# Expert rows gathered in quarters and turned by VectorE's 32x32 block transposes instead of TensorE

## The chip, the cores and the metric

One core of a Trainium2 chip. TensorE (PE) multiplies, PEld loads its weights, VectorE (DVE) and ScalarE (ACT) do elementwise work, GpSimd (POOL) issues the indirect gathers, SyncE (SP) most other DMAs. The metric is the time of one execution in microseconds, the median of three runs.

## The reference

A per-sample linear map, then a mixture of experts with a shared expert, and a residual. All float32.

```python
w = weights[subjects]; xc = einsum('bct,bcd->bdt', x, w)     # 64 samples -> 4096 tokens of 512
xf = xc.reshape(-1, 512); probs = softmax(xf @ gate_w.T)      # 8 experts
top_p, top_i = top_k(probs, 2)
h = silu(xf @ fc1[e].T) * (xf @ fc2[e].T)                     # F = 352 per expert
out_e = h @ proj[e].T;  y = sum over the two experts of top_p * out_e
shared = silu(xf @ s1.T) * (xf @ s2.T) @ sp.T                 # F = 1408
x + (y + sigmoid(xf @ shared_gate.T) * shared)
```

## The kernel before

Every float32 product is made of three fp32r products: an operand a is split into `a_hi` (a rounded) and `a_lo` (a - a_hi), and `product` issues hi*hi, hi*lo and lo*hi into one PSUM bank. So each operand is rounded once (`_hi`, mostly ScalarE) and subtracted once (`_lo`, VectorE).

The program has three stages. Until about 347 us: the map, the logits, a part of the shared expert and the routing (the functions `slot_table`, `tile_experts`, `slot_tokens`). From there to about 800 us: the experts. After that: the rest of the shared expert, with the experts' rows gathered back (`late_...`).

In the expert stage the 8192 (token, expert) choices lie in 71 rows of 128 tokens, sorted by expert. Rows form 29 tiles: W is two rows (256 tokens), S one, Q four. Their order (the constant `KINDS`) is ten W, seven pairs of an S and a Q, three lone Q, two W. S and Q are done together by `single_and_quad`, the others by `expert_up_stage` and `expert_down` on TensorE and `tile_step` on VectorE and ScalarE.

A row's way: `gather_row` on GpSimd fetches 128 token rows of 512 floats from `xf_dram` by `token_of` into one of four buffers `rows`; it waits until the row four back is turned (`ex.t_done`). TensorE turns it with four 128x128 transposes (`transpose_row`, L957) into PSUM bank `bank_t[row % 2]`. These do not stand in a block: `turning` and `small` slip one after each matmul of the tile before (`expert_down`, `single_up`). ScalarE rounds the bank to `x_hi` (`split_row`), VectorE subtracts to `x_lo` (`rest_row`, L1810). Then the tile's up products (L980, L1116) can start.

A tile's work, all for chunks 2, 0, 1 of the hidden width (96, 128, 128): up products into `bank_h`; ScalarE's gate `g_sb` (L1475); VectorE's product `h_sb` (L1802), its rounding `h_hi` (L1804, a CAST) and `h_lo` (L1806) in `hidden`; down products into `bank_o`, chunks 2 and 0 first, chunk 1 after; ScalarE copies the result to `res`. In between, the next tile's weights are split: `w_hi` and `wp_hi` by ScalarE (seven pieces, L1318), `w_lo` and `wp_lo` by VectorE (L1948, L1951). Each engine's queue is in program order, so the place of a step in `tile_step` decides what stands behind it.

In this text "chunk 0" of a tile is the first one done (hidden 96), "chunk 1" and "chunk 2" the next.

## Time and profile before

| | us |
|---|---|
| median of 3 runs | 1236.31 (1236.27 to 1237.17) |
| span of the profiled execution | 1236.6 |
| expert stage, first to last up product | about 347.6 to 800 |
| one W tile | 13.24 |
| one pair S+Q | 32.57 |
| one lone Q | 25.67 |

The profiled execution's own time is given by its span. "x8" behind a group is the number of instructions in it, "<-" in brackets names what ended the idle time ahead of an instruction. TensorE's clock is granted in full (9 tenths or more) in all 40 slices.

### The profile page before, as it was taken

How to read it: one execution, taken by the hardware profiler on the slowest of the kernel's cores; microseconds unless marked ns; L12 is line 12 of the kernel's file. 1: busy time of each engine (PE TensorE's matmuls, PEld its weight loads, DVE VectorE, ACT ScalarE, POOL GpSimd, SP SyncE). 2: the span in 40 equal slices, each digit the busy share in tenths (PEclk: the TensorE clock that was granted, in tenths of full speed). 3: DMA queues.
4: the chain of work that ended last, by engine and by line, in shares of the span. 5: the costliest groups of instructions: out<-in, count | busy, mean ns of one | idle time of the engine just before them, and what ended most of it. 6: DMA issues, size and time to landing. Idle time of an engine off the chain costs nothing.

```text
span 1236.6 us, 17462 instructions
## 1 busy us (share of the span) xinstructions
PE 1226.4 (99%) x6182; PEld 1024.2 (83%) x6182; DVE 847.7 (69%) x1373; ACT 471.4 (38%) x776; POOL 280.6 (23%) x386
## 2 busy tenths in 40 slices
PE   9999999999999999999999999999999999999998
PEld 7888788888899998888888888888878888788887
DVE  5554545787687777666666656677788787777865
ACT  5323332311156666555555544541232232123121
POOL 3577777000111112111111111005012200400200
PEclk9999999999999999999999999999999999999999
DMA  9698977222576777666666675279759658866552
GB/s 331 210 332 285 354 282 270 74 97 102 212 255 226 248 257 249 214 211 204 207 212 207 210 264 172 93 259 355 243 178 328 222 161 287 280 185 209 186 169 94
DMA packets 111684, 276.32 MB, mean 223 GB/s; under 512 B 11794, under 2 KB 11922, under 8 KB 106994
## 3 DMA queue, kind: packets, MB, share of 16 engines
q1 hardware_dynamic: 61410, 153.20, 35.0%
q10 hardware_dynamic: 35808, 64.63, 15.8%
q0 software_dynamic: 14384, 57.42, 13.9%
q8 instruction: 48, 0.79, 0.3%
q14 instruction: 34, 0.28, 0.1%
HBM read 206.53 MB, written 68.68 MB: 223 GB/s over the span
## 4 chain that ended last, share of the span: by engine, by line
PE 86%; DVE 1%; issue 1%; ACT 1%; POOL 0%; POOLq 0%; DVEq 0%; ACTq 0%
PE bank_h L980 36%; PE bank_o L980 21%; PE bank_h L1234 12%; PE bank_t L1234 9%; PE bank_t L957 2%; PE bank_h L1116 2%; PE bank_t L980 0%; PE bank_o L898 0%; PE bank_t L1080 0%; PE bank_t L888 0%; PE bank_h L1186 0%; DVE rawp L2060 0%; POOL raw L778 0%; DVE h_sb L1989 0%; POOLq L815 0%
## 5 line engine op out<-in xcount | busy, mean ns | idle before, releaser
L980 PE MATMUL bank_h<-x_hi,w_hi 128*128 128x512 f32 (+1 forms) x704 | 254.9, 362 | 0.2
L980 PE MATMUL bank_h<-x_hi,w_lo 128*128 128x512 f32 (+1 forms) x704 | 247.5, 352 | 0.0
L980 PE MATMUL bank_h<-x_lo,w_hi 128*128 128x512 f32 (+1 forms) x704 | 247.1, 351 | 0.0
L980 PE MATMUL bank_o<-wp_hi,h_hi 128*128 128x512 f32 (+1 forms) x433 | 176.1, 407 | 1.9 <-DVE res L2125 1.3
L846 POOL DMA_INDIRECT rows<-xf_rows,token_of x71 | 69.3, 977 | 478.6 <-PE bank_t L957 360.6
L980 PE MATMUL bank_o<-wp_lo,h_hi 128*128 128x512 f32 (+1 forms) x433 | 174.4, 403 | 0.0
L980 PE MATMUL bank_o<-wp_hi,h_lo 128*128 128x512 f32 (+1 forms) x433 | 173.7, 401 | 0.0
L980 PEld LDWEIGHTS bank_h<-x_hi,w_lo 128*128 128x128 f32 x704 | 133.2, 189 | 18.5
L980 PEld LDWEIGHTS bank_h<-x_hi,w_hi 128*128 128x128 f32 x704 | 133.4, 189 | 16.4 <-DVE x_lo L1810 1.1
L980 PEld LDWEIGHTS bank_h<-x_lo,w_hi 128*128 128x128 f32 x704 | 133.6, 190 | 14.9
L1948 DVE TENSOR_TENSOR w_lo<-raw,w_hi 128x640 fp32r<-128x640 f32 (+1 forms) x116 | 93.3, 834 | 23.8 <-ACT w_hi L1318 23.8
L1318 ACT ACTIVATE w_hi<-raw 128x704 fp32r<-128x704 f32 (+1 forms) x127 | 98.3, 812 | 3.7 <-DMA rawp<-ewp 3.3
L980 PEld LDWEIGHTS bank_o<-wp_hi,h_hi 128*128 128x128 f32 (+1 forms) x433 | 81.5, 188 | 20.7 <-DVE res L2125 2.2
L980 PEld LDWEIGHTS bank_o<-wp_hi,h_lo 128*128 128x128 f32 (+1 forms) x433 | 81.4, 188 | 18.7
L980 PEld LDWEIGHTS bank_o<-wp_lo,h_hi 128*128 128x128 f32 (+1 forms) x433 | 81.6, 189 | 17.9
L857 POOL DMA_INDIRECT rows<-slot_rows,slot_of x32 | 33.7, 1053 | 269.3 <-DVE res L2060 182.4
L1802 DVE TENSOR_TENSOR h_sb<-bank_h,g_sb 128x512 f32<-128x512 f32 (+1 forms) x76 | 45.8, 603 | 49.3 <-ACT g_sb L1475 28.4
L957 PE MATMUL bank_t<-cst,rows 128*128 128x128 f32 x284 | 76.2, 272 | 0.0
L1234 PE MATMUL bank_h<-w_hi,x_lo 128*128 128x512 f32 x224 | 74.4, 390 | 0.8 <-DVE raw L2085 0.8
L1475 ACT ACTIVATE g_sb<-bank_h 128x256 f32<-128x256 f32 (+3 forms) x66 | 31.7, 480 | 112.4 <-PE bank_h L980 78.3
L1318 ACT ACTIVATE h_hi<-raw 128x512 fp32r<-128x512 f32 x56 | 35.4, 633 | 92.2 <-DVE raw L2096 57.4
L1386 ACT ACTIVATE g_sb<-bank_h 128x512 f32<-128x512 f32 x32 | 19.1, 597 | 133.9 <-PE bank_h L980 126.2
(269 smaller groups left out, 2455.9 us busy)
## 6 DMA issues: line engine op xcount, KB each, us to landing
raw<-ew SPq DMA_DIRECT2D x29, 1408.0 KB
w_early<-late_up ACTq DMA_DIRECT2D x81, 256.0 KB
slot_rows<-res SPq DMA_DIRECT2D x32, 512.0 KB, 3.3
rawp<-ewp SPq DMA_DIRECT2D x29, 512.0 KB
x_hi<-late_up ACTq DMA_DIRECT2D x54, 256.0 KB
x_lo<-late_up ACTq DMA_DIRECT2D x54, 256.0 KB
late_up<-raw POOLq DMA_DIRECT2D x7, 1792.0 KB, 7.1
xt_in<-xf_transposed SPq DMA_DIRECT2D x11, 1024.0 KB, 7.8
```

Of the source, the lines that this page charges most:

```text
L846: pool.indirect_dma_start(rows[:, row % 4, :], None, xf_dram, bass.IndirectOffsetOnAxis(token_of[:, HALF_OF[row]:HALF_OF[row] + 1].bitcast ...
L857: pool.indirect_dma_start(picks[u][:, k, :], None, slot_dram, bass.IndirectOffsetOnAxis(slot_of[:, k, t:t + 1].bitcast(U32), 0),).then_inc ...
L957: m = pe.transpose(bank_t[row % 2][:, k * P:(k + 1) * P], rows[:, row % 4, k * P:(k + 1) * P], ident)
L980: mm = pe.matmul(dst, a, m, start=(first and i == 0), stop=(last and i == 2))
L1116: m = pe.matmul(bank, w12_hi[:, hi + FOLD_AT:hi + E_HI], x[part], start=(k == 0 and part == 0), stop=(k == KC - 1 and part == 1))
L1234: m = pe.matmul(bank[:, :], halves[w][:, k, :], x2[x][:, k, :], start=(first and k == 0 and i == 0), stop=(k == 1 and i == 2), skip_group_ ...
L1318: copy = lambda o, i: nc.scalar.activation(o, i, ACT.Copy)
L1386: nc.scalar.activation(g_sb[:, (j % 2) * BN:(j % 2 + 1) * BN], bank_h[2 * (j % 2)][:, :], ACT.Silu).then_inc(f.g_ready, 1)
L1475: m = nc.scalar.activation(g_sb[0:fn, hidden_at(i, at)], gate[0:fn, :], ACT.Silu)
L1802: nc.vector.tensor_tensor(source, up, gate, ALU.mult).then_inc(f.h_mul, 1)
L1948: nc.vector.tensor_tensor(lo, raw, hi, ALU.subtract).then_inc(ex.w_lo, 2 if single and k == KC - 1 else 1)
```

## The change

Three things. A token's row of 512 floats is gathered as four pieces of 128 floats, the numbers of which (4 x token + quadrant) are made by four small matmuls (`spread_tokens`), so that the 32 partitions of a group hold pieces of 32 tokens, and the 16 block transposes of a 32x32 grid, side by side, give columns of all 128 tokens. VectorE turns each row by one STREAM_TRANSPOSE (`turn_row`), and the experts' up weights are laid out to match (`ew12` on the host). In W tiles other than the first and the last, `h_hi` is rounded by ScalarE (`expert_round`) and VectorE's `h_lo` becomes a step of its own (`hidden_rest`). Two halves of `x_hi`, `x_lo` are now used in turn by W tiles, and the single's operands lie elsewhere.

```diff
@@ gpsimd
-            pool.wait_ge(routing_done, 1)
+            pool.wait_ge(pieces_known, 1)
+            xf_pieces = xf_dram.rearrange("t (q c) -> (t q) c", q=QUADRANTS)
             def gather_row(row):
                 at_least(pool, ex.t_done, row - 3)
-                pool.indirect_dma_start(rows[:, row % 4, :], None, xf_dram,
-                                        bass.IndirectOffsetOnAxis(token_of[:, HALF_OF[row]:HALF_OF[row] + 1].bitcast(U32), 0),
-                                        ).then_inc(ex.rows_loaded[row % 4], 16)
+                half = HALF_OF[row]
+                for g in range(QUADRANTS):
+                    pool.indirect_dma_start(rows[:, row % 4, g * P:(g + 1) * P], None, xf_pieces,
+                                            bass.IndirectOffsetOnAxis(piece_of[:, g, half:half + 1].bitcast(U32), 0),
+                                            ).then_inc(ex.rows_loaded[row % 4], 16)
@@ tensor
-            def transpose_row(row, ks=range(KC)):
...
-                    m = pe.transpose(bank_t[row % 2][:, k * P:(k + 1) * P], rows[:, row % 4, k * P:(k + 1) * P], ident)
...
-            def first_turns():
+            def spread_tokens():
                 pe.wait_ge(routing_done, 1)
-                for row in range(2):
-                    transpose_row(row)
+                for g in range(QUADRANTS):
+                    m = pe.matmul(bank_t[1][:, g * HALVES:(g + 1) * HALVES],
+                                  spread_w[:, g * P:(g + 1) * P], tok_f, start=True, stop=True)
+                m.then_inc(tokens_spread, 1)
...
-            shared_step(0, BLOCKS - 1, at({0: table(6), 1: table(7)}), at({1: [first_turns]}))
+            shared_step(0, BLOCKS - 1, at({0: table(6), 1: table(7), 2: [spread_tokens]}))
@@ scalar
+            def expert_round(i, at):
+                j = ORDER[at]
+                fn, n = FCH[j][1], ROWS[KINDS[i]] * P
+                act.wait_ge(ex.h_mul, 3 * i + at + 1)
+                copy(h_hi[0:fn, j, 0:n], h_sb[0:fn, hidden_at(i, at)]).then_inc(ex.h_hi, 1)
...
                     if not first:
                         expert_gate(i, at)
-                for row in turned_early(i):
+                    if at == 0:
+                        for row in beside:
+                            split_row(row)
+                    if rounded_by_act(i):
+                        expert_round(i, at)
+                for row in turned_early(i)[len(beside):]:
                     split_row(row)
@@ vector
+            def row_pieces():
+                dve.wait_ge(tokens_spread, 1)
+                link(nc.vector.tensor_scalar(piece_f, bank_t[1][:, 0:QUADRANTS * HALVES], float(QUADRANTS), const("quad"),
+                                             ALU.mult, ALU.add))
+                nc.vector.tensor_copy(piece_of[:, :, :].rearrange("p g h -> p (g h)"), piece_f).then_inc(pieces_known, 1)
...
+            def turn_row(row):
+                dve.wait_ge(ex.rows_loaded[row % 4], 16 * QUADRANTS * (row // 4 + 1))
+                at_least(dve, ex.x_lo, row - 1)
+                nc.vector.transpose(bank_t[row % 2][:, :], rows[:, row % 4, :]).then_inc(ex.t_done, 1)
...
-            hiddens(0, BLOCKS - 1, between=steps_of({0: lambda: (tile_experts(), slot_tokens())}))
+            hiddens(0, BLOCKS - 1, between=steps_of({0: lambda: (tile_experts(), slot_tokens()), 2: row_pieces}))
...
+                if rounded_by_act(i):
+                    dve.wait_ge(ex.g_ready, 3 * i + at + 1)
+                    nc.vector.tensor_tensor(h_sb[0:fn, c], up[0:fn, :], g_sb[0:fn, c], ALU.mult).then_inc(ex.h_mul, 1)
+                else:
+                    hidden(ex, 3 * i + at, ...
...
                     split_w(i + 1, u, pieces, single)
+                    if at == (1 if KINDS[i] == "Q" else 0):
+                        for row in order[0:2]:
+                            turn_row(row)
                     if not first:
                         expert_hidden(i, at)
+                    if at == 0:
+                        for row in beside:
+                            rest_row(row)
+                    if at < 2:
+                        hidden_rest(i, at)
```

TensorE, the end of a W tile's up products and the start of its down products, before:

```order
1289 L980 MATMUL bank_h<-x_hi,w_lo 128x256
1290 L980 MATMUL bank_o<-wp_hi,h_hi 128x512
1291 L957 MATMUL bank_t<-cst,rows 128x128
1292 L980 MATMUL bank_o<-wp_lo,h_hi 128x512
1293 L957 MATMUL bank_t<-cst,rows 128x128
1294 L980 MATMUL bank_o<-wp_hi,h_lo 128x512
```

and after:

```order
1289 L978 MATMUL bank_h<-x_hi,w_lo 128x256
1290 L978 MATMUL bank_o<-wp_hi,h_hi 128x512
1291 L978 MATMUL bank_o<-wp_lo,h_hi 128x512
1292 L978 MATMUL bank_o<-wp_hi,h_lo 128x512
1293 L978 MATMUL bank_o<-wp_hi,h_hi 128x512
```

The transposes (`bank_t<-cst,rows`, 284 in all) are gone; the order of the products is the same.

VectorE, the second W tile up to the last of its three chunks, before:

```order
393 L1960 TENSOR_TENSOR h_sb<-bank_h,h_sb 64x256
394 L1802 TENSOR_TENSOR h_sb<-h_sb,g_sb 96x256
395 L1804 CAST h_hi<-h_sb 96x256
396 L1806 TENSOR_TENSOR h_lo<-h_sb,h_hi 96x256
397 L1948 TENSOR_TENSOR w_lo<-raw,w_hi 128x640
398 L1802 TENSOR_TENSOR h_sb<-bank_h,g_sb 128x256
399 L1804 CAST h_hi<-h_sb 128x256
400 L1806 TENSOR_TENSOR h_lo<-h_sb,h_hi 128x256
401 L1948 TENSOR_TENSOR w_lo<-raw,w_hi 128x640
402 L1951 TENSOR_TENSOR w_hi<-raw,w_hi 128x4x64
403 L1948 TENSOR_TENSOR wp_lo<-rawp,wp_hi 128x512
```

and after:

```order
398 L1834 STREAM_TRANSPOSE bank_t<-rows 128x512 x2
399 L1995 TENSOR_TENSOR h_sb<-bank_h,h_sb 64x256
400 L2000 TENSOR_TENSOR h_sb<-h_sb,g_sb 96x256
401 L1827 TENSOR_TENSOR x_lo<-bank_t,x_hi 128x4x128 x2
402 L2009 TENSOR_TENSOR h_lo<-h_sb,h_hi 96x256
403 L1983 TENSOR_TENSOR w_lo<-raw,w_hi 128x640
404 L2000 TENSOR_TENSOR h_sb<-bank_h,g_sb 128x256
405 L2009 TENSOR_TENSOR h_lo<-h_sb,h_hi 128x256
406 L1983 TENSOR_TENSOR w_lo<-raw,w_hi 128x640
407 L1986 TENSOR_TENSOR w_hi<-raw,w_hi 128x4x64
408 L1983 TENSOR_TENSOR wp_lo<-rawp,wp_hi 128x512
409 L2000 TENSOR_TENSOR h_sb<-bank_h,g_sb 128x256
```

Two transposes stand ahead of the first chunk, both `x_lo` moved from the tile's end to ahead of that chunk's `h_lo`, and the CASTs are gone; each `h_lo` now waits for ScalarE. A pair of `w_lo` stands ahead of the first row in both.

GpSimd, the gathers of the expert stage, before and after:

```order
490 L846 DMA rows<-xf_rows,token_of 128x512 x71
```

```order
490 L867 DMA rows<-xf_rows,piece_of 128x128 x284
```

Each row's gather became four, issued one after the other.

## Rows read from the trace of the kernel before

**Rows 1.** The page: busy time of each engine, share of the span, number of instructions.
```profile
PE 1226.4 (99%) x6182; PEld 1024.2 (83%) x6182; DVE 847.7 (69%) x1373; ACT 471.4 (38%) x776; POOL 280.6 (23%) x386
```

**Rows 2.** The page's groups: busy, mean ns of one, idle before.
```profile
L957 PE MATMUL bank_t<-cst,rows 128*128 128x128 f32 x284 | 76.2, 272 | 0.0
```

**Rows 3.** Timeline, TensorE, a W tile's last and first matmuls: start, duration.
```profile
414.03 0.39 PE L980 MATMUL bank_o<-wp_hi,h_lo 128*128 128x512 f32 x1
414.26 0.28 PE L980 MATMUL bank_h<-x_hi,w_hi 128*128 128x256 f32 x1
414.38 0.28 PE L980 MATMUL bank_h<-x_lo,w_hi 128*128 128x256 f32 x1
```

**Rows 4.** Windows of a W tile, a pair, a lone quad: PE, PEld, DVE, ACT, POOL, clock, DMA.
```profile
401.02:414.26 13.24, 13.24 (x95) 12.22 (x94) 10.12 (x20) 8.68 (x17) 1.89 (x2) 1.00 0.69 244
514.81:547.38 32.57, 32.52 (x162) 26.92 (x161) 20.84 (x34) 17.85 (x33) 4.75 (x5) 1.00 0.64 215
726.92:752.59 25.67, 25.67 (x122) 20.78 (x121) 13.93 (x23) 11.91 (x21) 3.81 (x5) 1.00 0.49 167
```

**Rows 5.** Timeline, VectorE, the last chunk of a lone quad.
```profile
777.28 0.69 DVE L1802 TENSOR_TENSOR h_sb<-bank_h,g_sb 128x512 f32<-128x512 f32 x1 [1.89 <-ACT g_sb L1475]
778.01 0.43 DVE L1804 CAST h_hi<-h_sb 128x512 fp32r<-128x512 f32 x1
...
779.08 0.68 DVE L1948 TENSOR_TENSOR wp_lo<-rawp,wp_hi 128x512 fp32r<-128x512 f32 x1
779.68 1.28 DVE L1810 TENSOR_TENSOR x_lo<-bank_t,x_hi 128x512 fp32r<-128x512 f32 x2
```

**Rows 6.** Timeline, VectorE, a W tile.
```profile
415.77 1.56 DVE L1948 TENSOR_TENSOR w_lo<-raw,w_hi 128x640 fp32r<-128x640 f32 x2 [1.72 <-ACT w_hi L1318]
...
421.47 0.82 DVE L1948 TENSOR_TENSOR w_lo<-raw,w_hi 128x640 fp32r<-128x640 f32 x1
422.21 0.42 DVE L1951 TENSOR_TENSOR w_hi<-raw,w_hi 128x256 fp32r<-128x256 f32 x1
422.54 0.68 DVE L1948 TENSOR_TENSOR wp_lo<-rawp,wp_hi 128x512 fp32r<-128x512 f32 x1
423.15 0.42 DVE L1802 TENSOR_TENSOR h_sb<-bank_h,g_sb 128x256 f32<-128x256 f32 x1
423.60 0.30 DVE L1804 CAST h_hi<-h_sb 128x256 fp32r<-128x256 f32 x1
423.93 0.42 DVE L1806 TENSOR_TENSOR h_lo<-h_sb,h_hi 128x256 fp32r<-128x256 f32 x1
424.27 0.69 DVE L1948 TENSOR_TENSOR wp_lo<-rawp,wp_hi 128x512 fp32r<-128x512 f32 x1
```

**Rows 7.** Timeline, ScalarE, the same W tile.
```profile
414.95 1.46 ACT L1318 ACTIVATE w_hi<-raw 128x704 fp32r<-128x704 f32 x2
416.85 0.38 ACT L1475 ACTIVATE g_sb<-bank_h 96x256 f32<-96x256 f32 x1 [0.44 <-PE bank_h L1116]
...
420.70 1.14 ACT L1318 ACTIVATE wp_hi<-rawp 128x512 fp32r<-128x512 f32 x2
```

**Rows 8.** Line L846: duration min/median/max; and its timeline.
```profile
L846 POOL DMA_INDIRECT rows<-xf_rows,token_of x71: 940/945/1462, 326.9 to 758.0; - x71
...
328.29 0.97 POOL L846 DMA_INDIRECT rows<-xf_rows,token_of  x1 [0.30 <-issue]
```

**Rows 9.** Timelines at the stage's start; and a DMA issue with its landing time.
```profile
325.83 0.20 DVE L1797 CAST token_of<-raw 128x71 int32<-128x71 f32 x1
...
326.95 1.04 POOL L846 DMA_INDIRECT rows<-xf_rows,token_of  x1 [115.85 <-DVE token_of L1797]
...
332.44 0.69 DVE L1806 TENSOR_TENSOR h_lo<-h_sb,h_hi 128x512 fp32r<-128x512 f32 x1
...
347.65 0.34 PE L980 MATMUL bank_h<-x_hi,w_hi 128*128 128x256 f32 x1
...
out<-res SPq DMA_DIRECT2D x4, 256.0 KB, 2.0
```

More of the change, by code:

```diff
@@ L119 @@
 _at = 0
-for _name, _n in (("ident", P), ("before", P), ("rev", E * TILES), ("col", P), ("pidx", 1),
+for _name, _n in (("ident", P), ("before", P), ("rev", E * TILES), ("col", P), ("pidx", 1), ("quad", 1),
                   ("choice_tile", CHOICES), ("thr", THR), ("key", XT), ("single_key", XT)):
@@ L200, in row_x, with by_quads @@
                 return one_x[part]
-            return ((x_hi, x_lo) if KINDS[i] == "Q" else ex_x)[part][:, :, r * P:(r + 1) * P]
+            return tile_x(part, i)[:, :, r * P:(r + 1) * P]
         def turned(row):
-            return bank_t[row % 2][:, :].rearrange("p (k t) -> p k t", k=2 if KINDS[TILE_OF[row]] == "S" else KC)
+            return bank_t[row % 2][:, :].rearrange("p (q k t) -> p k q t", q=QUADRANTS, t=QUAD)
+        def by_quads(a):
+            return a.rearrange("p k (q t) -> p k q t", t=QUAD)
         def tile_x(part, i):
-            return (x_hi, x_lo)[part][:, :, :] if KINDS[i] == "Q" else ex_x[part]
+            return (x_hi, x_lo)[part][:, :, :] if KINDS[i] == "Q" else ex_x[i % 2][part]
         def row_bank(i, r):
@@ L949, in front_slot_map, with product @@
                         ).then_inc(cond_done, 1)
-            def transpose_row(row, ks=range(KC)):
-                if 0 in ks:
-                    pe.wait_ge(ex.rows_loaded[row % 4], 16 * (row // 4 + 1))
-                    at_least(pe, ex.x_lo, row - 1)
-                for k in ks:
-                    m = pe.transpose(bank_t[row % 2][:, k * P:(k + 1) * P], rows[:, row % 4, k * P:(k + 1) * P], ident)
-                if KC - 1 in ks:
-                    m.then_inc(ex.t_done, 1)
-            def turning(order, starts=(0, 4, 12, 17, 23)):
-                todo = {at + k: (row, k) for row, at in zip(order, starts) for k in range(KC)}
-                slots = [0]
-                def small(i=0):
-                    if slots[0] in todo:
-                        row, k = todo.pop(slots[0])
-                        transpose_row(row, (k,))
-                    slots[0] += 1
-                return small, todo
-            def product(dst, stat, moving, first, last, small=None):
+            def product(dst, stat, moving, first, last):
                 (sh, sl), (mh, ml) = stat, moving
@@ L1356, in split_row @@
                 act.wait_ge(ex.t_done, row + 1)
-                copy(row_x(0, row), turned(row)).then_inc(ex.x_hi, 1)
+                copy(by_quads(row_x(0, row)), turned(row)).then_inc(ex.x_hi, 1)
             def split_shared(n, q, part=(0, 1)):
@@ L1809, in rest_row, with turn_rows @@
                 dve.wait_ge(ex.x_hi, row + 1)
-                nc.vector.tensor_tensor(row_x(1, row), turned(row), row_x(0, row), ALU.subtract).then_inc(ex.x_lo, 1)
+                nc.vector.tensor_tensor(by_quads(row_x(1, row)), turned(row), by_quads(row_x(0, row)), ALU.subtract
+                                        ).then_inc(ex.x_lo, 1)
+            def turn_row(row):
+                dve.wait_ge(ex.rows_loaded[row % 4], 16 * QUADRANTS * (row // 4 + 1))
+                at_least(dve, ex.x_lo, row - 1)
+                nc.vector.transpose(bank_t[row % 2][:, :], rows[:, row % 4, :]).then_inc(ex.t_done, 1)
+            def turn_rows(order, ahead=0):
+                for n, row in enumerate(order):
+                    if n >= ahead:
+                        turn_row(row)
+                    if n:
+                        rest_row(order[n - 1])
+                for row in order[-1:]:
+                    rest_row(row)
             def split_shared(n, q, part=(0, 1)):
@@ L1981, in single_and_quad @@
                 split_w(i + 1, u, (0,))
-                for row in turned_late(i):
-                    rest_row(row)
+                turn_rows(turned_late(i))
                 split_w(i + 1, u, (1,))
@@ L2169, in constants @@
         "pidx": np.arange(P)[:, None],
+        "quad": np.arange(P)[:, None] // QUAD,
         "choice_tile": np.tile(np.arange(CHOICES) % TILES, (P, 1)),
```

94 lines of the change are left out of this document (62 added, 32 removed).

## The prediction, made before the changed kernel ran

> **What bounds the kernel.** I read the page first. TensorE is busy for 99% of the span [rows 1], so anything it stops doing is worth its full price, if its operands still arrive. The transposes that go are 284 matmuls of 272 ns, 76.2 us of busy time [rows 2]. That sum overstates them, because busy times of pipelined matmuls overlap. The timeline of one W tile (two rows, 256 tokens) gives the real price [rows 3]. A matmul over 512 columns starts 0.23 us after the one before (414.03 to 414.26), one over 256 columns 0.12 us after (414.26 to 414.38). The tile has 68 of the latter and 18 of the former, 8.16 + 4.14 = 12.30 us, and it takes 13.24 us [rows 4]. The rest, 0.94 us, is its eight transposes: 0.12 us each, so 284 x 0.12 = 34 us is the most the change can give. The tiles' windows show that TensorE has no idle time there, VectorE is busy 76% of a W tile, 64% of a single-and-quad pair and 54% of a lone quad, and GpSimd 14% [rows 4].
>
> **Part 1, TensorE.** 71 rows are turned, four transposes each. Of these, 46 rows are turned in S and Q steps (2 late ones in the first single's, 5 in each of six quads before a single, 4 in each of three quads, 2 in the last quad). The others are 2 at the start and 23 in W tiles. Removing them gives 2.4 us per pair (20 x 0.12), 1.9 us per lone quad and 0.94 us per W tile, where TensorE stays the last. So each step has to be tested for what is late next.
>
> **Part 2, VectorE's transpose.** No row shows one. It passes 512 elements per lane, as x_lo's subtraction does, of which two end after 1.28 us and one holds VectorE for 0.61 [rows 5]. From below, a CAST of 512 takes 0.43 us, 0.36 if the next overlaps its end as there [rows 5]; from above, two passes, 1.22 us. I take 0.61, since only this cast between two SBUF tiles shows the lower rate, and the transpose writes PSUM. The Trainium skill ("Vector Engine (DVE) Microarchitecture Reference", section 3.8) says that the transposing front end sustains one element per cycle and lane; no run here shows it, and it would leave the sum as it is.
>
> **Part 3, a W tile after the change.** VectorE gets two transposes and loses three CASTs; ScalarE gets three roundings. Busy time barely changes, but the work now passes DVE-ACT-DVE once more for each chunk. I walk one tile, t = 0 at its first matmul (414.26 in the trace). Durations to the next start are from the timelines: w_lo 0.74, fold 0.33, wp_lo 0.61, product 0.45 until its reader starts, h_lo 0.34, x_lo 0.61 on VectorE [rows 5, 6]; on ScalarE w_hi 0.70, wp_hi 0.52 and a gate 0.38 [rows 7], and x_hi 0.60, as the first of two wp_hi. The rounding of 256 columns I take at 0.38, as the gate of the same size.
> ScalarE first copies out the last tile's rows and starts w_hi at 0.69 (414.95); VectorE's w_lo pair starts at 1.51 (415.77) and holds it until 2.98. Two transposes: 4.20. Fold-add and product of chunk 0: product done at 5.10 (ScalarE's copies are ready before that). Two x_lo: 6.22. h_lo of chunk 0: 6.56. w_lo: 7.30. Product of chunk 1: 7.72, rounding on ScalarE 7.75 to 8.13, h_lo 8.16 to 8.58. TensorE has finished its up products at 8.16 and waits for that until 8.63, 0.47 us. ScalarE, held up by the rounding, does a w_hi and two wp_hi and the last gate until 10.2. VectorE waits for w_hi until 8.87, then w_lo, fold, wp_lo: 10.53, product 10.95, wp_lo 11.5, h_lo 11.88. TensorE wants it at 8.63 + 12 x 0.23 = 11.4 and gets it at 11.93, then six matmuls, 1.36: the tile takes 13.3 us. Before it takes 13.24. So what TensorE no longer does is given back to a chain over VectorE and ScalarE; nine W tiles (1 to 9) and tile 27 come out at 0, together about +0.5 us. Each 0.1 us more or less per transpose moves a tile by 0.2.
>
> **Part 4, quads.** In a lone quad the deadline is the next tile's first matmul, 8.16 us after the last up product (24 + 12 matmuls of 0.227). From there: gate until 0.8, product, cast and h_lo until 2.6 and wp_lo until 3.2 (1.80 and 0.60 us from start to start [rows 5]), then x_lo, transpose, x_lo, transpose, x_lo at 0.61 each 6.2, the last x_hi until 6.3, the last x_lo 7.05. That is 1.1 us in time, at 1.22 us per transpose just late. After a pair the next tile is a single, which needs one row early, and the four others only 3.8 us later. So quads and pairs run at TensorE's pace: 46 x 4 x 0.12 = 22.1 us gained.
>
> **Part 5, GpSimd.** Each row is now four gathers instead of one, 284 instead of 71. One takes 0.945 us in the median and up to 1.46, and the next starts 0.30 after its end [rows 8]: 1.25 us, or 5.0 us per row. A W tile needs 10.0 of its 13.3 us, a pair 25 of 30.2, a lone quad 20 of 23.8. In a pair the fifth row's buffer is free only at the single's early turn; its gather ends 7 us later and is wanted 12 us later. So GpSimd hides, with 16% to spare in the tightest step. Beyond 1.49 us per piece the lone quads are bound by it.
>
> **Part 6, the start.** This is a clear loss. Before, token_of is ready at 326.03 and the first gather starts at 326.95 [rows 9]. Now TensorE spreads the numbers after its third chunk and VectorE turns them into pieces after that chunk's h_lo, which leaves it free at 333.05 [rows 9]. Two operations of 284 columns, 0.4 us each, and the same 0.92 us lag: gathers start at 334.8. Row 1 needs eight, to 345.0, plus landing, about 2 us as for the small stores (2.0 [rows 9]): 347. Its transpose, w_lo, x_lo of row 0, row sum, w_lo, fold, x_lo of row 1 follow in this order: 0.7 + 0.74 + 0.61 + 0.67 + 0.74 + 0.33 + 0.69 = 4.5. The first expert matmul starts at 351.5 instead of 347.65 [rows 9], +3.8. In tile 0 the two transposes and x_lo stand ahead of the second chunk's product: it runs at 361, h_lo at 362.1, while TensorE wants it at 351.5 + 8.16 = 359.7. The tile ends at 366.3 instead of 361.2, +1.3 more. Start together +5.1 us.
>
> **Sum.** -22.1 + 5.1 + 0.5 = -16.5 us on a span of 1236.6; the median of the runs is 0.3 less, 1236.3. Forecast 1219.8, say 1219.5.
>
> **Rivals.**
> *GpSimd becomes the bound (slower).* More issues, in the same stretches in which VectorE works. If each piece cost the longest row seen, 1.46 + 0.30 = 1.76 us, the 284 would take 500 us from 334.8, row 70 lands at 837, and tile 28 could start only at about 839 instead of some 798: 1236 + 41 = 1277. It costs nothing below 1.49 us per piece, cancels the gain at about 1.60 and makes the kernel slower from there. For it: a few gathers do take 1.4. Against it: the median is 0.945 with VectorE 76% busy [rows 4, 8], and a piece has as many elements as a row. The Trainium skill ("SBUF - State Buffer", the trap "DVE blocks DMA" under "SBUF: two separate sides") says that GpSimd cannot write descriptors while VectorE runs an fp32 SBUF-to-SBUF copy. By it the CASTs hold up gathers; the change takes them out of nine W tiles and leaves three in each quad.
> *The transposes take two passes, or pieces of a quarter of the size cost the DMA engines as much as whole rows.* With 1.22 us a W tile takes 14.5, ten of them +12, tile 0 and the quads about 1 more: 1233. DMA is busy 69% of a W tile and moves 3.2 MB (244 GB/s x 13.24 us) [rows 4]. The two gathered rows are 0.52 MB of it, a sixth; at four times their time the share goes to 1.03, and with the load bunched at one part of the tile it stretches by some 1 us, ten of them 10: 1230.
> *W tiles gain too.* If the transpose holds VectorE 0.36 us, or the chain is shorter than walked, W tiles fall to 12.8, or at TensorE's floor to 12.3: 4.5 to 10 us better, 1215 to 1209.
> *The quads come late as well.* TensorE does a row in 0.48 us and VectorE in 0.61, and the turned row now stands in VectorE's queue between other tiles' steps. If what I walked for lone quads (1.1 us to spare) and pairs is 2 us longer, three quads and six pairs lose about half of their 22.1 us: 1230. Against it: VectorE is idle for 46% of a lone quad and 36% of a pair [rows 4]. The Trainium skill ("VectorE: DVE Perf Modes", "Rules for kernel authors") advises TensorE for a 128x128 transpose where a PSUM destination will do, as it does here; by that rule the work should stay.
>
> **Chances.** Forecast with its own range, 1214.5 to 1225: 0.53. W tiles gain: 0.17. Slow transposes 0.05, slow pieces 0.05, late quads 0.05, all 1225 to 1234. About no change: 0.05. GpSimd as the bound, over 1238.8: 0.10. The range 1209 to 1231 leaves the GpSimd case and the ends of the others out. A measurement here can tell about 0.2%, 2.5 us. Faster 0.85, same 0.05, slower 0.10.
>
> **What would show it.** TensorE: no bank_t transposes in expert tiles, idle time of 0.4 to 1 us per W tile with h_lo as releaser, none in quads; period of a W tile 13.3, of a pair 30.2, of a lone quad 23.8. First gather near 334.8, first expert matmul near 351.5. The transpose near 0.69 us busy. GpSimd's distance of pieces 1.25 us. The forecast is wrong if the W period differs by over 0.3 us (ten tiles), if TensorE waits in quads for x_lo, or if VectorE waits at a transpose for its row.

## The result, and the profile after

The changed kernel takes 1228.41 us (median of four executions, 1228.17 to 1232.84) against 1236.74 (four, 1236.27 to 1238.37): a ratio of 0.9933, 95% interval 0.9906 to 0.9959. It is 8.3 us faster; forecast were 16.8. The execution in the profile is the slowest of the four (1232.84; the others 1228.17 to 1228.51), so two more profiles of the same kernel, again and again5, stand beside it below.

The busy times of the page after stand against [rows 1]:

```profile
PE 1203.3 (98%) x5906; PEld 1003.2 (82%) x5906; DVE 881.5 (72%) x1419; ACT 478.3 (39%) x806; POOL 518.7 (42%) x599
```

TensorE lost 276 instructions and 23 us of busy time, and now it waits. Its waits in the same profile (what it ran, what it waited for, us in total, times, longest):

```profile
PE bank_o L978 <- DVE h_lo L2009: 5.9, 19, 0.6
PE bank_o L978 <- DVE h_lo L1823: 4.8, 1, 4.8
PE bank_h L978 <- DVE x_lo L1827: 4.4, 2, 3.0
...
PE bank_h L978 <- ACT res L1310: 0.9, 1, 0.9
```

The first line is the ten W tiles in which ScalarE rounds, two waits each but one. The second is one wait in tile 0, the third one ahead of tile 0 (3.0) and one in the first single (1.4), the last one at a pair. None of these was in the profile before. The windows that answer to [rows 4], a W tile, a pair, a lone quad:

```profile
412.75:426.15 13.40, 12.83 (x88) 11.53 (x86) 10.26 (x19) 9.56 (x20) 8.72 (x9) 1.00 0.73 241
586.43:616.74 30.31, 30.25 (x141) 25.20 (x141) 23.82 (x39) 17.82 (x33) 20.50 (x21) 1.00 0.70 230
731.65:755.31 23.66, 23.66 (x106) 19.55 (x104) 16.49 (x26) 11.48 (x22) 18.17 (x19) 1.00 0.58 186
```

The steady states are nearly as forecast (13.3, 30.2, 23.8). Most of what is missing lies at the start, in tile 0 above all; the first pairs lose some 3 us more. VectorE's timeline there (start, duration, what ended the idle time before):

```profile
357.91 0.42 DVE L1823 TENSOR_TENSOR h_lo<-h_sb,h_hi 96x256 fp32r<-96x256 f32 x1
358.25 1.55 DVE L1983 TENSOR_TENSOR w_lo<-raw,w_hi 128x640 fp32r<-128x640 f32 x2
359.72 0.71 DVE L1834 STREAM_TRANSPOSE bank_t<-rows 128x512 f32<-128x512 f32 x1
363.32 0.73 DVE L1834 STREAM_TRANSPOSE bank_t<-rows 128x512 f32<-128x512 f32 x1 [2.89 <-DMA rows<-xf_rows,piece_of]
363.96 1.45 DVE L1827 TENSOR_TENSOR x_lo<-bank_t,x_hi 128x512 fp32r<-128x512 f32 x2
365.32 0.41 DVE L1819 TENSOR_TENSOR h_sb<-bank_h,g_sb 128x256 f32<-128x256 f32 x1
...
366.10 0.42 DVE L1823 TENSOR_TENSOR h_lo<-h_sb,h_hi 128x256 fp32r<-128x256 f32 x1
```

VectorE waits 2.89 us for row 3's pieces, with the second chunk's product and h_lo queued behind. TensorE starts when that h_lo has come:

```profile
366.67 0.48 PE L978 MATMUL bank_o<-wp_hi,h_hi 96*128 96x512 f32 x1 [4.81 <-DVE h_lo L1823]
366.98 0.56 PE L978 MATMUL bank_o<-wp_lo,h_hi 96*128 96x512 f32 x1
367.35 0.63 PE L978 MATMUL bank_o<-wp_hi,h_lo 96*128 96x512 f32 x1
367.77 0.63 PE L978 MATMUL bank_o<-wp_hi,h_hi 128*128 128x512 f32 x1
368.20 0.63 PE L978 MATMUL bank_o<-wp_lo,h_hi 128*128 128x512 f32 x1
```

After its wait its matmuls stand 0.43 us apart instead of 0.23, and the windows after both of tile 0's waits show why: the granted clock (the number ahead of the DMA share) is at half, the lower of its two levels, for part of each.

```profile
352.00:356.00 4.00, 4.00 (x24) 4.00 (x25) 2.36 (x4) 0.50 (x2) 3.08 (x4) 0.67 0.68 247
...
366.60:370.50 3.90, 3.83 (x10) 3.04 (x11) 3.83 (x8) 1.53 (x3) 2.99 (x4) 0.56 0.14 34
```

The length of the program ahead of the expert tiles varies by up to 3 us from execution to execution (the copy named next starts at 324.15 us in fill and at 326.87 in late_first, which are the same up to it), so the stage is best counted from one instruction near its start, the copy of the slot numbers by VectorE (L1801, in the kernel before L1794). By the timelines, in us:

| profile | copy | first expert matmul | tile 1 starts | copy to tile 1 | tile 0 takes |
|---|---|---|---|---|---|
| before | 325.29 | 347.65 | 361.21 | 35.9 | 13.6 |
| changed | 325.94 | 351.96 | 372.44 | 46.5 | 20.5 |
| again | 325.02 | 350.52 | 370.47 | 45.5 | 20.0 |
| again5 | 324.25 | 350.51 | 368.37 | 44.1 | 17.9 |
| tile0_late | 324.17 | 349.70 | 366.25 | 42.1 | 16.6 |
| hold | 324.52 | 350.45 | 368.74 | 44.2 | 18.3 |
| whole | 324.57 | 348.38 | 365.05 | 40.5 | 16.7 |
| fill | 324.15 | 350.02 | 367.96 | 43.8 | 17.9 |
| fill5 | 324.79 | 350.40 | 368.53 | 43.7 | 18.1 |
| pe_first | 325.15 | 348.44 | 361.96 | 36.8 | 13.5 |

### The profile page after: what moved, and what is told of

It is laid out like the page before. It is cut to its first block, busy times and chain, and to the rows that moved or that the text cites. A ratio compares the mean times of both kernels' runs of the same rounds, so it can differ in the third digit from the quotient of the medians.

```text
span 1230.7 us, 17198 instructions
## 1 busy us (share of the span) xinstructions
PE 1203.3 (98%) x5906; PEld 1003.2 (82%) x5906; DVE 881.5 (72%) x1419; ACT 478.3 (39%) x806; POOL 518.7 (42%) x599
## 3 DMA queue, kind: packets, MB, share of 16 engines
q1 hardware_dynamic: 61410, 153.20, 35.9%
## 4 chain that ended last, share of the span: by engine, by line
PE 69%; DVE 10%; DMA 3%; issue 3%; ACT 2%; POOL 2%; POOLq 0%; SPq 0%; ACTq 0%; DVEq 0%
PE bank_h L978 27%; PE bank_o L978 18%; PE bank_h L1226 12%; PE bank_t L1226 9%; DVE w_lo L1983 2%; PE bank_h L1114 1%; ACT w_hi L1310 1%; POOL rows L867 1%; DVE wp_lo L1983 1%; DVE x_lo L1827 1%; DVE bank_t L1834 1%; DMA rawp<-ewp 1%; DMA xf_transposed<-xt 1%; DVE h_sb L2000 1%; DMA x_hi<-late_up 1%
## 5 line engine op out<-in xcount | busy, mean ns | idle before, releaser
L867 POOL DMA_INDIRECT rows<-xf_rows,piece_of x284 | 305.9, 1077 | 246.7 <-DVE piece_of L1814 121.9
L978 PE MATMUL bank_o<-wp_hi,h_hi 128*128 128x512 f32 (+1 forms) x433 | 174.3, 402 | 12.8 <-DVE h_lo L2009 5.9
L978 PE MATMUL bank_o<-wp_lo,h_hi 128*128 128x512 f32 (+1 forms) x433 | 169.9, 392 | 0.0
L978 PE MATMUL bank_o<-wp_hi,h_lo 128*128 128x512 f32 (+1 forms) x433 | 169.7, 392 | 0.0
L878 POOL DMA_INDIRECT rows<-slot_rows,slot_of x32 | 34.9, 1089 | 256.7 <-DVE res L2122 190.9
L978 PEld LDWEIGHTS bank_o<-wp_hi,h_hi 128*128 128x128 f32 (+1 forms) x433 | 81.7, 189 | 36.8 <-issue 10.9
L1983 DVE TENSOR_TENSOR wp_lo<-rawp,wp_hi 128x512 fp32r<-128x512 f32 (+1 forms) x87 | 57.6, 685 | 11.4 <-ACT wp_hi L1310 10.8
L1575 ACT ACTIVATE raw<-bank_t 128x512 f32<-128x512 f32 x28 | 16.8, 599 | 123.4 <-PE bank_t L1226 123.4
```

The source lines that it names most:

```text
L867: pool.indirect_dma_start(rows[:, row % 4, g * P:(g + 1) * P], None, xf_pieces, bass.IndirectOffsetOnAxis(piece_of[:, g, half:half + 1].bi ...
L878: pool.indirect_dma_start(picks[u][:, k, :], None, slot_dram, bass.IndirectOffsetOnAxis(slot_of[:, k, t:t + 1].bitcast(U32), 0),).then_inc ...
L978: mm = pe.matmul(dst, a, m, start=(first and i == 0), stop=(last and i == 2))
L1575: nc.scalar.activation(g1_sb, bank_t[0][:, :], ACT.Silu).then_inc(late.g1, 1)
L1983: nc.vector.tensor_tensor(lo, raw, hi, ALU.subtract).then_inc(ex.w_lo, 2 if single and k == KC - 1 else 1)
```

## The experiments

**The changed kernel again.**

> The changed kernel once more, unaltered, for a second profile and as the neighbour of the next three. In its first profile (1232.8 us, where the three other runs took 1228.3) TensorE waits 4.8 us in tile 0 for h_lo, behind a VectorE transpose that waits 2.9 us for row 3's pieces, and then works nine matmuls at 0.43 us instead of 0.23. Theory 1: that wait and the slow stretch are always there, in the shorter runs only smaller; tile 1 then starts at 366 to 370 instead of 372.4, and the median is 1228.4. Theory 2: the shorter runs have no wait there at all, tile 1 starts at about 365, and the missing microseconds must be sought elsewhere.

Measured 1228.93 us (four executions, 1228.22 to 1230.26), span of the profiled one 1226.5. The wait for h_lo (4.28 us) and the slow stretch are there. Theory 1 holds, with a spread: tile 0 took 20.5, 20.0 and (again5) 17.9 us in three profiles of the same program.

**The transposes of tile 0 at its end.**

```diff
 def turned_beside(i):
-    if not order or ...:
+    if i == 0 or not order or ...:
         return []
...
-if at == (1 if KINDS[i] == "Q" else 0):       # VectorE, tile_step
+if i and at == (1 if KINDS[i] == "Q" else 0):
     for row in order[0:2]:
         turn_row(row)
...
-turn_rows(order[len(beside):], 2 - len(beside))
+turn_rows(order[len(beside):], 2 - len(beside) if i else 0)
```

> Only tile 0 is changed: its two transposes, the ScalarE copies and the x_lo subtractions of rows 2 and 3 stand at the end of the tile instead of ahead of the second chunk's product. Theory 1 (the late piece matters because it stands in VectorE's queue ahead of h_lo): the wait for h_lo and the half-speed stretch behind it go, tile 1 starts at 364 to 366, the kernel takes 3 to 6 us less than the changed one beside it: 1222 to 1225 us. Theory 2 (row 3's pieces are late whatever stands behind them): TensorE waits for x_lo at tile 1 instead, which starts at 369 or later, and the time stays within 1 us of 1228.4.

Measured 1225.93 us (1224.06 to 1227.15), 3.0 less than again beside it. The wait for h_lo in tile 0 is gone; TensorE waits 2.5 us for x_lo at tile 1, which starts 42.1 us after the copy instead of 45.5. Theory 1, just outside its ranges (1222 to 1225 us, tile 1 at 364 to 366; measured 1225.93 and 366.25): the order on VectorE makes the late row expensive. A wait remains, since the last x_lo stands near the end of VectorE's queue of the tile.

**Weights of tile 2 held until row 3 has landed.**

```diff
 sp.wait_ge(ex.w_lo, RESTS * (i + 1))
+if i == 0:
+    sp.wait_ge(ex.rows_loaded[3], 16 * QUADRANTS)
 load_expert(i + 2, i % 2)
```

> The changed kernel, in which SyncE issues the weights of tile 2 (2.1 MB, until now 0.2 us after row 3's last piece) only after row 3 has landed. Theory 1 (row 3's pieces land late because they share the DMA engines with these weights): VectorE's wait at the second transpose of tile 0, 1.9 to 2.9 us in two profiles, falls below 0.5 us, TensorE's wait for h_lo from 4.3 to 2.5 or less, tile 1 starts 2 us earlier after the first expert matmul, 18 instead of 20 us; the weights come 1 us later and are not late for tile 1; 1226 us. Theory 2 (gathers land 6 us after their issue on an empty queue too): nothing moves, 1228.5 to 1229.

Measured 1226.93 us (1225.94 to 1227.42; before on that chip 1237.14, ratio 0.9917 against 0.994 for again). VectorE's two transposes stand side by side, with no wait (first fence), and SyncE issues the weights at 357.43 (second):

```profile
358.82 1.31 DVE L1836 STREAM_TRANSPOSE bank_t<-rows 128x512 f32<-128x512 f32 x2
```

```profile
357.43 0.34 SPq L626 DMA_DIRECT2D raw<-ew  x1
```

In the changed kernel SyncE issues them at 355.70, and row 3's last piece, issued by GpSimd at 355.53, is waited for until 363.32, 6.9 us after the end of its issue. In hold SyncE, which waits for the row, goes on 2.5 us after the end of the last piece's issue (354.98). Theory 1 for the cause of the late row: counted from the copy, the second transpose starts at 34.9 us here and at 37.4, 36.3 and 36.6 in changed, again and again5.

The gain is another matter. TensorE's wait falls to 2.65 us and tile 0 takes 18.3 us, but again5, without the edit, has 2.65 and 17.9, and tile 1 starts 44.2 us after the copy here and 44.1 there. The intervals of the two ratios (0.99 to 0.9933, and 0.9923 to 0.9957 for again) overlap. What stands in the way is TensorE's clock. The first 5 us of tile 0's up products in hold, and in whole (the next experiment):

```profile
350.00:355.00 5.00, 4.55 (x26) 4.55 (x27) 2.86 (x5) 0.41 (x2) 4.07 (x4) 0.66 0.71 246
```

```profile
350.00:355.00 5.00, 5.00 (x44) 5.00 (x43) 3.42 (x8) 2.62 (x5) 0.00 (x0) 1.00 0.90 299
```

Behind a wait of 2.89 us the up products take 9.8 us in hold, behind one of 0.79 us 8.4 in whole; so chunk 0 and all of VectorE's work behind it come later, and h_lo starts TensorE 12.5 us after the first expert matmul instead of 10.9.

**One gather per row.** The values are not the reference's.

```diff
-for g in range(QUADRANTS):
-    pool.indirect_dma_start(rows[:, row % 4, g * P:(g + 1) * P], None, xf_pieces, ...)
+pool.indirect_dma_start(rows[:, row % 4, :], None, xf_dram, ...)   # by token number
```

> One gather of a whole row where the changed kernel has four gathers of pieces (the transposes then read rows in the wrong arrangement: the values are not the reference's, the work on all other engines is the same). Theory 1 (the pieces cost only at the start and where rows are late): the first expert matmul starts with little idle time, at 348, tile 0 is 14.6 us long as its chain demands, W tiles stay at 13.4, pairs and quads at 30.3 and 23.65, the single's wait of 1.3 us for x_lo stays: 1228.5 - 3 - 5 = 1220 to 1221 us. Theory 2 (pieces also hold up W tiles or pairs, by queues or by VectorE's side of the memory): the W period falls below 13.2, or pairs below 30.2, 1217 us or less.

Measured 1223.18 us (1221.92 to 1224.34), 5 to 6 less than the changed kernel and 2 above the forecast of 1220 to 1221. W tiles 13.40, pairs 30.3, lone quads 23.65, the single's wait 1.40: nothing in the steady state moves, so pieces cost at the start only. Theory 1 for that, but tile 0 is 16.7 us long and not 14.6: its wait for h_lo is 2.46, as the prediction had it, and the window from that wait's end to tile 1 has a clock of 0.71:

```profile
348.40:359.20 10.80, 8.38 (x68) 8.18 (x68) 9.07 (x18) 6.67 (x14) 1.90 (x2) 1.00 0.80 291
359.20:365.00 5.80, 5.76 (x18) 4.61 (x19) 4.56 (x9) 1.95 (x4) 0.00 (x0) 0.71 0.37 106
```

18 matmuls over 512 columns take 5.8 us instead of 4.2 there.

**TensorE kept at work in the waits.**

```diff
+def fill(n):
+    for _ in range(n):
+        pe.transpose(bank_h[3][:, 0:P], ident, ident)
 # ahead of tile 0's up products: fill(20); ahead of its down products: fill(34)
```

> The changed kernel with 54 more TensorE instructions whose output nobody reads: 20 transposes of a constant before tile 0's first matmul and 34 before its first down matmul, 0.12 us each, in the stretches in which TensorE waits (2.2 to 3.0 and 4.3 to 6.1 us in the profiles). Nothing else moves. Theory 1 (the granted clock halves because TensorE idled): with work in the wait the clock stays at 1.0, tile 0's up matmuls take 8.2 us again instead of 9.9, its down matmuls 4.2 instead of 5.8; tile 1 starts 3 to 3.5 us earlier after the first expert matmul, 16.5 to 17 us instead of 20, and the kernel takes 1225 to 1226 us. Theory 2 (the slow stretches come from something else at that place, such as the DMA load, busy to 98% there): the clock falls as before, 1228.5 to 1229 us.

Measured 1229.01 us (ten executions, 1225.73 to 1235.32; before 1236.58). In the profile the clock is 1.00 throughout, as theory 1 has it, and tile 0 takes 17.9 us (16.5 to 17 forecast), but the median does not fall. So it ran once more beside the unchanged kernel:

> The changed kernel, unaltered, as the neighbour of fill5. Both theories: 1228 to 1229 us, tile 0 about 20 us long, a granted clock of 0.5 in two stretches of it.

> The kernel fill once more, beside the changed kernel on the same chip. Theory 1 (the slow stretches cost their 2 us in every run, and the spread of the first ten runs was that of another part of the program): the median is 1.5 to 2.5 us below that of again5. Theory 2 (TensorE's extra work in the waits, or what it shifts, gives the 2 us back): the two medians are within 0.7 us of each other.

Measured 1228.94 (1226.94 to 1231.92) and 1228.99 us (1226.69 to 1230.78; before 1236.83): no difference. The windows, again5 first, then fill5:

```profile
350.50:355.00 4.50, 4.49 (x21) 4.49 (x22) 2.42 (x4) 0.00 (x0) 3.59 (x4) 0.50 0.72 249
```

```profile
350.40:355.00 4.60, 4.60 (x38) 4.60 (x39) 3.07 (x6) 1.85 (x5) 3.61 (x4) 1.00 0.73 253
```

After 3.23 us of waiting TensorE does 21 matmuls in 4.5 us, with the wait filled 38 in 4.6. So here it is the waiting that halves the clock, not the DMA share, which is equal. But the time gained runs into row 3. VectorE at the two transposes, again5 and fill5:

```profile
359.48 0.71 DVE L1834 STREAM_TRANSPOSE bank_t<-rows 128x512 f32<-128x512 f32 x1
360.83 0.73 DVE L1834 STREAM_TRANSPOSE bank_t<-rows 128x512 f32<-128x512 f32 x1 [0.64 <-DMA rows<-xf_rows,piece_of]
```

```profile
357.40 0.72 DVE L1842 STREAM_TRANSPOSE bank_t<-rows 128x512 f32<-128x512 f32 x1
361.05 0.73 DVE L1842 STREAM_TRANSPOSE bank_t<-rows 128x512 f32<-128x512 f32 x1 [2.94 <-DMA rows<-xf_rows,piece_of]
```

VectorE is there 2.1 us earlier and waits 2.3 us longer. Counted from the copy, the second transpose starts at 36.6 and 36.3 us, and at 37.4 and 36.3 in the profiles changed and again. The stretch at half clock ahead of it is covered by that; only one behind the wait for h_lo, as in changed and again (nine matmuls 0.2 us longer each, 1.8 us), costs its length, and again5 shows none there:

```profile
364.20:368.30 4.10, 4.10 (x18) 3.41 (x19) 4.03 (x9) 1.85 (x4) 3.26 (x3) 1.00 0.17 46
```

The medians are theory 2's. But the edit did not keep the clock up in every execution. The mean granted clock is 1.00 in 7 of the 15 executions of fill and fill5, with a median of 1226.7 us (1225.73 to 1230.49), and 0.997 to 0.999 in the other 8, with a median of 1229.2 (1228.07 to 1235.32). The changed kernel has 0.996 or 0.997 in all 13 of its executions. This split was made after the result, and the two groups overlap, so that a clock kept up is worth the 1.5 to 2.5 us of theory 1 is likely but not shown.

**TensorE turns the first two rows.** Rows 0 and 1 are gathered whole once the token numbers are there, tile 0's up weights come in the order of channels that fits them, and the pieces begin with row 2.

```diff
+if row < WHOLE:            # WHOLE = 2, GpSimd
+    pool.indirect_dma_start(rows[:, row % 4, :], None, xf_dram, ... token_of ...)
+    return
+def first_turns():         # TensorE, in the last shared block
+    for row in range(WHOLE):
+        ...
+        m = pe.transpose(bank_t[row][:, k * P:(k + 1) * P], rows[:, row, k * P:(k + 1) * P], ident)
+# tile 0: turn_row(2), turn_row(3) after expert_hidden(0, 1), their rest_row after expert_hidden(0, 2)
```

> Rows 0 and 1 are gathered whole as soon as the slot numbers are known and turned by TensorE as in the kernel before (tile 0's up weights are loaded with their rows in the order that fits this); pieces and VectorE's transposes begin with row 2. In tile 0 the transposes of rows 2 and 3 follow the second chunk's h_lo, their x_lo the last chunk's. Theory 1 (the start costs 3 to 4 us of waiting, tile 0 another 4, and each wait is followed by a stretch at half speed that costs 2 us more): TensorE does not idle for 2 us anywhere here, tile 1 starts at 362 instead of 370 to 372, and the kernel takes 1219 to 1221 us. Theory 2 (only the waits themselves count, the slow stretches come for another reason): the waits go, the slow stretches stay, 1223 us.

Measured 1220.49 us (1219.28 to 1220.78; before 1237.14, ratio 0.9863, interval 0.9847 to 0.988). Tile 1 starts 36.8 us after the copy, 0.9 later than in the kernel before, tile 0 takes 13.5 us, the clock is 1.00 throughout. Theory 1, within its range. This edit removes both waits and both stretches at half clock at once, so it does not tell their shares apart.

**W tiles: the transposes first.**

```diff
+early = at == 0 and rounded_by_act(i)         # VectorE, tile_step
+if early:
+    for row in order[0:2]:
+        turn_row(row)
 split_w(i + 1, u, pieces, single)
-if at == (1 if KINDS[i] == "Q" else 0):
+if not early and at == (1 if KINDS[i] == "Q" else 0):
     for row in order[0:2]:
         turn_row(row)
```

> In W tiles 1 to 9 and 27 VectorE makes its two transposes before the first two w_lo, in the 2.3 us in which it waits for ScalarE's w_hi, instead of after them; ScalarE's order is unchanged. Theory 1 (the chain over VectorE and ScalarE sets the W tile, and 1.2 us leave it): h_lo of the second chunk comes 0.8 us or more earlier, TensorE's two waits per W tile shrink or go, the period falls from 13.40 to between 12.3 and 12.7, ten tiles give 7 to 11 us: 1218 to 1221 us. Theory 2 (ScalarE's order sets it, VectorE only follows): period 13.2 or more, 1226 us or more.

Measured 1224.75 us (1222.87 to 1225.37), 4.2 less than again. The period is 13.0 (13.40), in tiles 1 to 8; tile 27 keeps its 13.6, since VectorE has another step of 1.22 us (L2093) in the idle time at its start. VectorE, before the w_lo that it used to wait for:

```profile
409.50 1.31 DVE L1834 STREAM_TRANSPOSE bank_t<-rows 128x512 f32<-128x512 f32 x2
411.87 1.56 DVE L1983 TENSOR_TENSOR w_lo<-raw,w_hi 128x640 fp32r<-128x640 f32 x2 [1.07 <-ACT w_hi L1310]
```

The wait at the second chunk is gone, the one of 0.2 us at the last chunk stays, behind ScalarE's rounding. The mechanism is that of theory 1 (12.3 to 12.7), the size lies between it and theory 2 (13.2 or more).

**W tiles: VectorE rounds again.**

```diff
 def rounded_by_act(i):
-    return KINDS[i] == "W" and 0 < i < XT - 1
+    return False
```

> The rounding of the gated products in W tiles goes back to VectorE (three casts of 0.33 us per tile), the transposes stay on VectorE beside the first chunk. Theory 1 (VectorE's own chain is the longer one): h_lo of the second chunk about 0.25 us later, that of the last 0.3 us later, period 13.7 instead of 13.4, the kernel 3 us longer: 1231 us. Theory 2 (the passage to ScalarE and back costs more than the cast): period 13.1, 1225.5 us.

Measured 1228.34 us (1227.10 to 1229.77), again 1228.93: same. The period is 13.3 instead of 13.4. The second chunk's h_lo is later (wait 0.72), the last chunk's in time. Neither theory's size: the rounding by ScalarE gains nothing in this order, and costs 0.1 us per tile.

**The first single's late rows first.** In `single_and_quad` VectorE calls `turn_row` for them ahead of `split_w(i + 1, u, (0,))`.

> Only the single-and-quad pairs change, and of these only the first has such rows: VectorE turns its two late rows ahead of the first w_lo instead of behind it, in the 0.9 us in which it waits for ScalarE. Theory 1 (the 1.3 to 1.4 us of TensorE waiting for x_lo at the first single come from the order on VectorE): the wait falls to 0.4 or less, 1 us less in all, 1227.5 to 1228 us. Theory 2 (the rows themselves are late, for want of their pieces): VectorE waits for the DMA there, and TensorE's wait stays at 1.3.

Measured 1228.14 us (1226.82 to 1230.28). The wait is 0.42 us instead of 1.3 to 1.4, and the pair 30.95 instead of 31.9. Theory 1 for the wait; 1228.14 against the 1228.4 to 1228.9 of the changed kernel is within the spread.

**Each transpose twice.** `turn_row` issues the instruction a second time, behind the first.

> The changed kernel with each of VectorE's 71 transposes made twice, into the same bank (0.61 us more each, 0.1 for the order between the two). Theory 1 (W tiles pay every microsecond of VectorE's chain, lone quads have 0.8 us to spare, pairs have nearly nothing, because ScalarE's copies of the last output rows stand behind the late rows' x_hi): W tiles 14.8 instead of 13.4, lone quads 24.2 instead of 23.65, pairs 31.6 instead of 30.3: 1228.5 + 14 + 2 + 8 + 2 = 1254 to 1256 us. Theory 2 (pairs have 2 us or more to spare): pairs stay at 30.3, 1246 to 1248 us.

Measured 1286.92 us, 58 more, twice as much as forecast. W tiles take 14.9 and 16.0 in turn. TensorE waits 1.9 us in each, and after every second wait its matmuls go over to 0.43 us:

```profile
418.80:434.81 16.01, 14.10 (x88) 12.73 (x86) 11.71 (x21) 9.59 (x20) 8.42 (x9) 0.89 0.59 204
434.81:449.73 14.92, 12.82 (x87) 11.53 (x86) 11.71 (x21) 9.61 (x20) 8.05 (x8) 1.00 0.65 214
```

```profile
429.03 0.47 PE L978 MATMUL bank_o<-wp_hi,h_hi 96*128 96x512 f32 x1 [1.91 <-DVE h_lo L2010]
...
429.80 0.40 PE L978 MATMUL bank_o<-wp_hi,h_hi 128*128 128x512 f32 x1
430.03 0.47 PE L978 MATMUL bank_o<-wp_lo,h_hi 128*128 128x512 f32 x1
430.30 0.63 PE L978 MATMUL bank_o<-wp_hi,h_lo 128*128 128x512 f32 x1
```

Pairs take 33.5 to 36.1 (the first 38.5), the three lone quads 26.3, 25.0 and 23.8. A pair pays at least 3.2 of the 3.5 us (5 x 0.7) that its transposes add, waiting for ScalarE's copies of output rows (`res`): at 30.3 us it has almost nothing to spare. Theory 1 for the places, not for the size: the six pairs alone add 28 to 30 us, where 8 were forecast.

**Versions that put it together.** best is pe_first, with the transposes first in W tiles 1 to 9 and 27 and VectorE rounding in them.

> The start of pe_first, transposes ahead of the first w_lo in W tiles 1 to 9, and there the rounding by VectorE. W tiles: turn_first had 13.0 with one wait left, for the last chunk's h_lo, behind ScalarE's rounding; rounding by VectorE had no such wait but 0.7 us at the second chunk, 13.28. Theory 1 (the two edits add, because each removes what the other leaves): 12.3 to 12.6 per W tile, nine tiles 8 us better than the changed kernel, with the start 1211 to 1213 us. Theory 2 (VectorE, busy 10.3 + 1 of 12.6 us, cannot hold that pace): 12.9 or more, 1215 us or more.

Measured 1215.60 us (1215.12 to 1216.98; before 1237.14, ratio 0.9828, interval 0.9812 to 0.9845). W tiles take 12.9. Theory 2: VectorE is busy 11.3 us of it and still waits 0.7 us each for w_hi and for the copies ahead of the fold-add.

> The kernel best with two moves: in W tiles 1 to 9 and 27 VectorE's two x_lo come after the second chunk's h_lo instead of ahead of its product, and the first single's late rows are turned first as in late_first. Theory 1 (the wait of 0.35 us for the second chunk's h_lo, 0.6 of each tile with the refilling of the pipeline, comes from these 1.2 us, and the last chunk has enough to spare): W tiles 12.3 to 12.4, ten tiles 6 us, the single 1 us: 1208 to 1210 us. Theory 2 (the last chunk's h_lo comes late instead, VectorE's load as a whole being the limit): 12.7 to 12.9, 1213 to 1215 us.

Measured 1215.57 us (1214.80 to 1216.32; before 1236.58). The wait of 0.35 us at the second chunk went, one of 0.49 at the last came, W tiles take 13.07, 0.2 us longer than in best and beyond even theory 2 (12.7 to 12.9, 1213 to 1215 us); its mechanism holds: VectorE's chain through the whole tile is the limit, not the place of x_lo.

> The kernel best with the first single's two late rows turned ahead of the first w_lo. Theory 1 (TensorE's wait at the first single, 1.6 us in best, falls by 1 us as it did in late_first): 1214.5 to 1215 us. Theory 2 (what is gained there is lost in the next pairs, where ScalarE's copies of the output rows are the last to come): 1215.5 us, as best.

Measured 1214.91 us (five executions, 1213.35 to 1216.64; before on the same chip 1236.83, ratio 0.9814, interval 0.9801 to 0.9828). The single's wait is 0.61 instead of 1.62 us, as theory 1 has it; the difference to best is within the spread. It has the lowest median here, 22 us below the kernel before and 14 below the changed one.

## Why the prediction was wrong

Two terms failed. The larger is tile 0's in Part 6: +1.3 us forecast, +4.3 to +6.9 measured. The other is the 22.1 us of Part 4, of which 18.6 to 19.4 came. The measured 1228.41 us lies outside the forecast's own range (1214.5 to 1225) and in the stretch that was given to slow transposes, slow pieces and late quads; of these only the last came about in part, for 3 of its 11 us, so that the number falls there partly by luck. Point by point, with the profile of the changed kernel:

- **Part 1, TensorE's price.** 0.12 us per transpose held where TensorE stays last: a steady pair gains 2.26 us (forecast 2.4), a lone quad 2.03 (1.9) [rows 4].
- **Part 2, the transpose.** 0.72 us busy and 0.64 held (0.69 and 0.61 forecast); two end after 1.31 us. The Trainium skill ("Vector Engine (DVE) Microarchitecture Reference", section 3.8) has one element per cycle and lane through the transposing front end; the trace agrees in so far as the transpose takes as long as the one pass of x_lo over the same 512 elements, 0.64 against 0.60 us held.
- **Part 3, W tiles.** The walk had the second chunk's h_lo start at 8.16 us and the last's end at 11.88; measured 8.14 and 11.85. The tile takes 13.40, not 13.3, because a wait costs more than it shows: 0.39 + 0.18 us of idle time, but the first matmul after them comes 0.67 and 0.57 us after its forerunner instead of 0.12 and 0.23, and the second is late too. Cost +0.7 for nine tiles and +0.4 for tile 27, where +0.5 was forecast for all. That the passage to ScalarE and back costs about what the casts did was right, and round_dve shows it (13.3 against 13.4).
- **Part 4, quads and pairs.** The sum of 22.1 was 18.6 in this profile, 19.4 and 18.9 in again and again5. The missing 3 us are waits of 1.39 us at the first single (late_first shows its cause, the place of two transposes), of 0.89 at a pair and of 0.41 at another, with the matmuls delayed behind them, and 0.14 in each steady pair. "To TensorE's pace" left out the first single, and that a pair's end hangs on ScalarE's copies behind the late rows.
- **Part 5, GpSimd.** The median of a piece is 0.945 us and the distance 1.25, as forecast; the mean of 1.08 has some at 1.4 and up to 3.0. It hides, whole shows it: W tiles and pairs do not get shorter. By the Trainium skill ("SBUF - State Buffer", the trap "DVE blocks DMA" under "SBUF: two separate sides") GpSimd's descriptors would wait for VectorE's fp32 copies. The traces here do not bear it out for the CASTs: in the changed kernel the 38 gathers that overlap a CAST take 1.04 us in the mean and the other 246 take 1.08; in round_dve, with the CASTs back, 66 take 1.04 and the other 218 also 1.08. The CASTs go from ten W tiles (1 to 9 and 27), not from nine.
- **Part 6, the start.** This is the step that failed most. First gather at 335.45 (334.8), first expert matmul at 351.96 (351.5): +3.1 to +3.9 us counted from the copy, as forecast (+3.8). Tile 0 was to add +1.3. It added 4.3 to 6.9. The term left out two things. Row 3's last piece lands 6 to 7 us after its issue, not 2, behind the 2.1 MB of tile 2's weights, which SyncE issues in the same microsecond (hold removes VectorE's wait by that alone). And TensorE's waits were priced at their length. The 2.4 us for h_lo, which the prediction had (2.46 in whole), came true, but the matmuls after it ran at half clock, for 1.6 us more in whole and 1.8 in changed; and behind the wait of 2.2 to 3.2 us ahead of the first expert matmul the up products of changed, again, again5 and hold took 1.4 to 2.6 us longer than those of whole. The row of landing times that was used, 2.0 us [rows 9], was of stores at another place of the program. Tile 0 in three parts (us):

| | up products | wait for h_lo | down products |
|---|---|---|---|
| forecast | 8.2 | 2.4 | 4.2 |
| changed | 9.9 | 4.8 | 5.8 |
| again | 9.9 | 4.3 | 5.8 |
| again5 | 11.0 | 2.7 | 4.2 |
| hold | 9.8 | 2.7 | 5.8 |
| whole | 8.4 | 2.5 | 5.8 |

So in the profile of again5 (span 1224.9) the stage's balance is: +8.2 to tile 1 (forecast +5.1), +0.9 for tiles 1 to 9, +0.4 for tile 27, -18.9 for singles and quads (-22.1): -9.4 instead of -16.5. The start and the quads miss by about as much there, 3.1 and 3.2 us. In changed and again the balance is -6.9 and -8.7, with 5.5 and 4.4 us missing at the start and 3.5 and 2.7 in the quads. What is left between these sums and the spans lies ahead of the copy and behind the expert tiles, where the program is the same.

The prediction named two signs of being wrong that were then seen: "if VectorE waits at a transpose for its row", and "if TensorE waits in quads for x_lo" (1.3 to 1.4 us, at the first single alone). Of the rivals, "W tiles gain too" fell, and the other orders came near its 12.8 us without reaching it (13.0 in turn_first, 12.9 in best). "GpSimd becomes the bound" fell, and so did both parts of "slow transposes, slow pieces": a transpose takes 0.72 us busy, and DMA is busy for 0.73 of a W tile, not more than all of it.

All 13 executions of the changed kernel have a mean clock of 0.996 or 0.997 and still lie between 1226.94 and 1232.84 us, so their spread is not the amount of time at half clock. It may come from where that time falls, in which changed and again5 differ, but that was not measured execution by execution and stays open. No run combines fill with hold, so it is also open how much of tile 0 the two would give back together.

## What to carry to other kernels

Ask of each wait what stands behind it in the same engine's queue: a transpose that waits for a row is cheap at the end of a tile and dear ahead of the product that TensorE needs. Ask of each transfer what else is issued in the same microsecond, and take its landing time from a row with that load. And price a wait of the engine that bounds the kernel above its length; after a removal that makes it fast, the start and the first tile, where nothing is buffered yet, decide how much of the gain is kept.
